# A graph network of four layers: setup loads in another order, five gathers fewer at the end of each edge pass, and layer-norm squares of the last stage on ScalarE

## The edit

- In the setup, `dst`, `src`, edge types and edge weights are loaded in five parts in place of three. The five small loads of the neighbouring batches' indices move from SyncE's queue to ScalarE's, with a semaphore of their own, and VectorE converts them after the scan. The load of the features moves behind the weights on ScalarE's queue, and is waited for in the next block.
- In the next block, the five VectorE operations on each group of windows are split into parts of 4 and 3 blocks.
- In all five edge passes the last batch gathers 3 tiles in place of 8. The last four batches (in the fifth pass, the last iteration) are unrolled behind the loop.
- In the node stage after the third pass, ScalarE makes the root of the layer norm ahead of the relu of a later group.
- In the last node stage, the squares of both layer norms are made by ScalarE into two buffers; VectorE centres in one step, and takes up the variance a step later, behind one reduction and the next product.

```diff
--- before.py
+++ after.py
@@ -37,6 +37,7 @@
 PAD_NODE = NPAD - 1
+LAST_TILES = -(-(N_EDGES - (NQ - 1) * EB) // P)
 SLOTS = 4
@@ -250,6 +251,7 @@
         iota_items = sb(edges_ctx, "iota_items", [P, NI], i32)
+        s_x = sem(edges_ctx, "s_x")
         full = N_EDGES // EB - QH
@@ -282,6 +284,7 @@
         s_dst = sem(inner, "s_dst")
+        s_near = sem(inner, "s_near")
         s_ew = sem(inner, "s_ew")
@@ -307,11 +310,16 @@
-            return [(lambda t: t[:, 0, :], a[0:QH * EB].rearrange("(q e) -> q e", e=EB)),
-                    (lambda t: t[0:full, 1, :], a[QH * EB:(QH + full) * EB].rearrange("(q e) -> q e", e=EB)),
-                    (lambda t: t[full:full + 1, 1, 0:rest], a[(QH + full) * EB:N_EDGES].rearrange("(q e) -> q e", q=1))]
+            cuts = (0, 96, QH), (0, 96, full)
+            parts = []
+            for h in range(HALVES):
+                for q0, q1 in zip(cuts[h], cuts[h][1:]):
+                    parts.append((lambda t, h=h, q0=q0, q1=q1: t[q0:q1, h, :],
+                                  a[(h * QH + q0) * EB:(h * QH + q1) * EB].rearrange("(q e) -> q e", e=EB)))
+            parts.append((lambda t: t[full:full + 1, 1, 0:rest], a[(QH + full) * EB:N_EDGES].rearrange("(q e) -> q e", q=1)))
+            return parts
+        EDGE_PARTS = 5
         CONSTANTS = 17
@@ -357,15 +365,6 @@
                     sp.dma_start(part(dst_i), a).then_inc(s_dst, 16)
-                sp.wait_ge(s_pad, 4)
-                last = ins["dst"][0:(2 * QH - 1) * EB].rearrange("(q e) -> q e", e=EB)
-                with nc.allow_non_contiguous_dma(reason="one index per batch"):
-                    sp.dma_start(prev_i[1:QH, 0:1], last[0:QH - 1, EB - 1:EB]).then_inc(s_dst, 16)
-                    sp.dma_start(prev_i[0:QH, 1:2], last[QH - 1:2 * QH - 1, EB - 1:EB]).then_inc(s_dst, 16)
-                    sp.dma_start(next_i[0:QH, 0:1], last[1:QH + 1, 0:1]).then_inc(s_dst, 16)
-                    sp.dma_start(next_i[0:QH - 2, 1:2], last[QH + 1:2 * QH - 1, 0:1]).then_inc(s_dst, 16)
-                    sp.dma_start(next_i[QH - 2:QH - 1, 1:2], ins["dst"][(2 * QH - 1) * EB:(2 * QH - 1) * EB + 1][None, :]).then_inc(s_dst, 16)
                 sp.wait_ge(s_pad, 5)
@@ -391,10 +390,15 @@
-                act.wait_ge(s_dst, 16 * 8)
-                act.wait_ge(s_pad, 2)
-                act.dma_start(X[:, 0:NB - 1, :], ins["x"][0:(NB - 1) * P, :].rearrange("(h l) d -> l h d", l=P)).then_inc(s_rest, 16)
-                act.dma_start(X[0:N_NODES - (NB - 1) * P, NB - 1, :], ins["x"][(NB - 1) * P:N_NODES, :]).then_inc(s_rest, 16)
+                act.wait_ge(s_pad, 4)
+                last = ins["dst"][0:(2 * QH - 1) * EB].rearrange("(q e) -> q e", e=EB)
+                with nc.allow_non_contiguous_dma(reason="one index per batch"):
+                    act.dma_start(prev_i[1:QH, 0:1], last[0:QH - 1, EB - 1:EB]).then_inc(s_near, 16)
+                    act.dma_start(prev_i[0:QH, 1:2], last[QH - 1:2 * QH - 1, EB - 1:EB]).then_inc(s_near, 16)
+                    act.dma_start(next_i[0:QH, 0:1], last[1:QH + 1, 0:1]).then_inc(s_near, 16)
+                    act.dma_start(next_i[0:QH - 2, 1:2], last[QH + 1:2 * QH - 1, 0:1]).then_inc(s_near, 16)
+                    act.dma_start(next_i[QH - 2:QH - 1, 1:2], ins["dst"][(2 * QH - 1) * EB:(2 * QH - 1) * EB + 1][None, :]).then_inc(s_near, 16)
                 act.wait_ge(s_pad, 7)
@@ -402,8 +406,9 @@
                     act.dma_start(a, b).then_inc(s_wts, 16)
-                act.wait_ge(s_rest, 16 * 8)
-                act.wait_ge(s_wts, 16 * len(loads(w2_raw)))
+                act.dma_start(X[:, 0:NB - 1, :], ins["x"][0:(NB - 1) * P, :].rearrange("(h l) d -> l h d", l=P)).then_inc(s_x, 16)
+                act.dma_start(X[0:N_NODES - (NB - 1) * P, NB - 1, :], ins["x"][(NB - 1) * P:N_NODES, :]).then_inc(s_x, 16)
+                act.wait_ge(s_rest, 16 * 2 * EDGE_PARTS)
                 nc.scalar.copy(src_f[:], src_i[:])
@@ -448,10 +453,7 @@
                 link(V.memset(far[0:1, 0:1], -1.0))
-                dve.wait_ge(s_dst, 16 * 8)
-                link(V.tensor_copy(next_f[:], next_i[:]))
-                link(V.tensor_copy(prev_f[:], prev_i[:]))
+                dve.wait_ge(s_dst, 16 * EDGE_PARTS)
                 V.tensor_copy(dst_f[:], dst_i[:]).then_inc(s_dstwin, 1)
@@ -469,10 +471,13 @@
                 link(TT(same[:, :, 1:EB], dst_f[:, :, 1:EB], dst_f[:, :, 0:EB - 1], ALU.is_equal))
-                dve.wait_ge(s_ew, 48)
+                dve.wait_ge(s_ew, 16 * EDGE_PARTS)
                 link(V.tensor_tensor_scan(running_w[:].rearrange("q h e -> q (h e)"), same[:].rearrange("q h e -> q (h e)"),
                                           ew_f[:].rearrange("q h e -> q (h e)"), 0.0, ALU.mult, ALU.add))
+                dve.wait_ge(s_near, 16 * 5)
+                link(V.tensor_copy(next_f[:], next_i[:]))
+                link(V.tensor_copy(prev_f[:], prev_i[:]))
                 link(TT(link_q[:], dst_f[:, :, 0], prev_f[:], ALU.is_equal))
@@ -645,6 +650,8 @@
+                act.wait_ge(s_x, 32)
                 def step(g, i, k, first):
@@ -717,15 +724,21 @@
                     dve.wait_ge(w_got[k], (i + 1) * (16 * GROUP))
-                    nodes = node_f[:, bass.ds(g * GROUP, GROUP)][:, :, None].to_broadcast([P, GROUP, P])
-                    TT(cmp[:], window[:, k, :, 0:P], nodes, ALU.is_equal).then_inc(w_chain, 1)
-                    dve.wait_ge(w_chain, g * 3 + 1)
-                    TT(window[:, k, :, P:2 * P], cmp[:], window[:, k, :, P:2 * P], ALU.mult).then_inc(w_chain, 1)
-                    TT(window[:, k, :, 0:P], window[:, k, :, 0:P], nodes, ALU.is_le).then_inc(w_chain, 1)
-                    dve.wait_ge(w_chain, g * 3 + 3)
-                    V.reduce_sum(upto[:, bass.ds(g * GROUP, GROUP)], window[:, k, :, 0:P], AX.X)
-                    V.reduce_sum(deg[:, bass.ds(g * GROUP, GROUP)], window[:, k, :, P:2 * P], AX.X).then_inc(w_taken, 1)
+                    parts = (0, 4), (4, GROUP)
+                    for a, z in parts:
+                        nodes = node_f[:, bass.ds(g * GROUP + a, z - a)][:, :, None].to_broadcast([P, z - a, P])
+                        TT(cmp[:, a:z, :], window[:, k, a:z, 0:P], nodes, ALU.is_equal).then_inc(w_chain, 1)
+                    for n, (a, z) in enumerate(parts):
+                        nodes = node_f[:, bass.ds(g * GROUP + a, z - a)][:, :, None].to_broadcast([P, z - a, P])
+                        dve.wait_ge(w_chain, g * 6 + n + 1)
+                        TT(window[:, k, a:z, P:2 * P], cmp[:, a:z, :], window[:, k, a:z, P:2 * P], ALU.mult).then_inc(w_chain, 1)
+                        TT(window[:, k, a:z, 0:P], window[:, k, a:z, 0:P], nodes, ALU.is_le).then_inc(w_chain, 1)
+                    for n, (a, z) in enumerate(parts):
+                        dve.wait_ge(w_chain, g * 6 + 2 * n + 4)
+                        V.reduce_sum(upto[:, bass.ds(g * GROUP + a, z - a)], window[:, k, a:z, 0:P], AX.X)
+                        last = V.reduce_sum(deg[:, bass.ds(g * GROUP + a, z - a)], window[:, k, a:z, P:2 * P], AX.X)
+                    last.then_inc(w_taken, 1)
                     dve.wait_ge(w_taken, g + 1)
@@ -879,6 +892,15 @@
+        def over_batches_but_last(engine, work):
+            skewed(engine, [(0, work)], first_at=SLOTS, total=NQ - SLOTS, unrolled=SLOTS)
+            for n in range(NQ - SLOTS, NQ):
+                work(n, n // SLOTS, n % SLOTS, False)
+        def tiles_gathered(n):
+            return LAST_TILES if isinstance(n, int) and n == NQ - 1 else QT
         def block_pass(tag, table, gathered, sums, weighted=False, types=None, squares=False, learn=False,
@@ -921,11 +943,11 @@
                             settled(pool)
-                            for u in range(QT):
+                            for u in range(tiles_gathered(n)):
                                 nc.gpsimd.indirect_dma_start(
                                     msg[:, k, u, 0:gathered], None, table,
                                     bass.IndirectOffsetOnAxis(idx[:, k, u:u + 1], 0)).then_inc(gathered_rows[k], 16)
-                        skewed(pool, [(0, gather)], first_at=SLOTS, total=NQ, unrolled=SLOTS)
+                        over_batches_but_last(pool, gather)
@@ -941,7 +963,7 @@
                                 nc.scalar.copy(msg[:, k, :, gathered:gathered + R], type_hot[:, bass.ds(n * QT, QT), :])
-                            act.wait_ge(gathered_rows[k], (i + 1) * (16 * QT))
+                            act.wait_ge(gathered_rows[k], i * (16 * QT) + 16 * tiles_gathered(n))
                             if weighted:
@@ -949,7 +971,7 @@
                             last.then_inc(batch_ready, 1)
-                        skewed(act, [(0, batch)], first_at=SLOTS, total=NQ, unrolled=SLOTS)
+                        over_batches_but_last(act, batch)
@@ -1416,7 +1438,7 @@
                         layernorm_root(act, var, rooted, g, v[:], rv[:])
-                    skewed(act, [(0, take_turned), (1, relu), (3, root_of)])
```

(38 more changed lines are left out.)

## The computation

```python
def _layernorm(x): ...            # over the last axis, eps 1e-5, no scale and shift
edge_index = jnp.stack([src, dst])                       # 200000 edges, sorted by dst
x = _layernorm(x + _L0_gnn_ref(x, edge_index, edge_weight, ...))   # 3 GCN convolutions, then [x, x4] @ lw + lb
x = _layernorm(x + _L1_gnn_ref(x, edge_index))           # std deviation of the neighbours
x = _layernorm(x + _L2_gnn_ref(x, edge_index, ...))      # linear of (x_i, x_j - x_i), batch norm, leaky relu, mean
x = _layernorm(x + _L3_gnn_ref(edge_index, edge_type_9, x, weights, biases))
...
def gcn_conv(x, w, b, row, col, ew, n):
    h = x @ w
    deg = jax.ops.segment_sum(ew, col, num_segments=n)
    dinv = jnp.where(deg > 0, jax.lax.rsqrt(deg), 0.0)
    norm = dinv[row] * ew * dinv[col]
    out = jax.ops.segment_sum(norm[:, None] * h[row], col, num_segments=n)
    return out + b
...
# _L3: 9 relations in two directions, only the last layer's weights reach the output
T = jnp.einsum('ne,reo->rno', embeddings, weights[l])
m0 = T[rel0, idx0] + biases[l][rel0]
m1 = T[rel1, idx1] + biases[l][rel1]
s = jax.ops.segment_sum(jnp.concatenate([m0, m1]), d, num_segments=N)
hidden = jnp.where(cnt[:, None] > 0, s / jnp.maximum(cnt, 1.0)[:, None], 0.0)
```

## Where the time went without the edit

| what | value |
|---|---|
| median of 3 runs | 11640.62 us (11632.36 to 11643.64) |
| the profiled execution | 11638.99 us, span 11637.0 us |
| busy: PE, DVE, ACT, POOL | 6675.9, 5207.9, 1847.8, 8063.0 us |
| share of the span: PE, DVE, ACT, POOL | 57%, 45%, 16%, 69% |
| mean granted TensorE clock | 0.608 |
| window gathers of the second block (L671) | 0.95 to 1.83 us each; the last group's reduction (L728) ends at 285.8 us |

### Profiler output for the unedited kernel

How to read it: one execution, slowest core, us unless ns; L and a number is a source line. 1 busy time by engine, 2 the same in 40 slices (tenths; PEclk the granted TensorE clock), 3 DMA queues, 4 the chain that set the end, 5 groups by cost and what they waited for, 6 DMA issues and landing times. The chain is left out here.

```text
span 11637.0 us, 171809 instructions
## 1 busy us (share of the span) xinstructions
PE 6675.9 (57%) x33618; PEld 5236.3 (45%) x33619; DVE 5207.9 (45%) x18753; ACT 1847.8 (16%) x7478; POOL 8063.0 (69%) x8346
## 2 busy tenths in 40 slices
PE   3455555578877775555555444444446565655656
PEld 3455555455555555555555444444433232223533
DVE  4433333377777762222223322222243333336979
ACT  2111111111111111111111000000010000001223
POOL 4777777677777767777775677777767777773055
PEclk7555555577777775555555666666655656565578
DMA  2111111100000010000000111111123333336920
GB/s 74 33 33 33 33 33 33 31 7 7 7 7 7 7 11 13 13 13 13 13 13 14 27 26 26 26 26 26 26 65 104 104 104 104 105 105 196 327 73 14
DMA packets 566275, 560.96 MB, mean 48 GB/s; under 512 B 254309, under 2 KB 332969, under 8 KB 566208
## 3 DMA queue, kind: packets, MB, share of 16 engines
q1 hardware_dynamic: 295258, 379.97, 9.8%
q0 software_dynamic: 264416, 174.74, 9.6%
q10 hardware_dynamic: 6534, 5.48, 0.2%
HBM read 332.32 MB, written 227.19 MB: 48 GB/s over the span
## 5 line engine op out<-in xcount | busy, mean ns | idle before, releaser
L925 POOL DMA_INDIRECT p4msg<-table,p4idx x1568 | 1507.0, 961 | 615.4 <-issue 477.5
L925 POOL DMA_INDIRECT p2msg<-table16b,p2idx x1568 | 1502.7, 958 | 514.1 <-issue 477.6
L925 POOL DMA_INDIRECT p3msg<-table,p3idx x1568 | 1492.7, 952 | 525.7 <-issue 477.5
L925 POOL DMA_INDIRECT p1msg<-table,p1idx x1568 | 1495.3, 954 | 505.2 <-issue 477.4
L1647 POOL DMA_INDIRECT e_msg<-table_q,e_idx x1568 | 1494.1, 953 | 488.8 <-issue 477.5
L1036 PE MATMUL p1acc<-p1msg,p1hot 128*128 x4736 | 1047.4, 389 | 953.6 <-ACT p1msg L947 798.0
L1036 PE MATMUL p3acc<-p3msg,p3hot 128*128 x4736 | 1050.3, 402 | 945.2 <-ACT p3msg L947 945.2
L1036 PE MATMUL p4acc<-p4msg,p4hot 128*128 x4736 | 940.0, 386 | 1071.9 <-ACT p4msg L950 1071.2
L1036 PEld LDWEIGHTS p1acc<-p1msg,p1hot 128*128 128x128 f32 x4736 | 1024.8, 331 | 976.8 <-issue 976.8
L1036 PEld LDWEIGHTS p3acc<-p3msg,p3hot 128*128 128x128 f32 x4736 | 1024.9, 331 | 971.1 <-issue 971.1
L1036 PEld LDWEIGHTS p4acc<-p4msg,p4hot 128*128 128x128 f32 x4736 | 895.2, 294 | 1116.8 <-issue 1116.8
(11 more groups left out here) (472 smaller groups left out, 10376.9 us busy)
## 6 DMA issues: line engine op xcount, KB each, us to landing
node_at_edge<-p1zeros SPq DMA_DIRECT2D x196, 256.0 KB
at_edge<-node_at_edge SPq DMA_DIRECT2D x196, 256.0 KB
messages<-hid SPq DMA_DIRECT2D x196, 256.0 KB, 2.3
segment_matrices<-e_seg SPq DMA_DIRECT2D x196, 256.0 KB, 2.2
f_hid<-messages SPq DMA_DIRECT2D x196, 256.0 KB
f_seg<-segment_matrices SPq DMA_DIRECT2D x196, 256.0 KB, 3.9
prefix<-f_sum SPq DMA_DIRECT2D x196, 256.0 KB, 3.9
p1msg<-table,p1idx POOLq DMA_INDIRECT x1568
```

What stands on the lines that cost most here:

```text
L925: nc.gpsimd.indirect_dma_start(msg[:, k, u, 0:gathered], None, table, bass.IndirectOffsetOnAxis(idx[:, k, u:u + 1], 0)).then_inc(gathered_ ...
```

## Forecast, written ahead of the run

It took GpSimd's gathers to pace the edge passes, and priced other stages by their own bounds: gathers 27, setup 25, root 17, squares 20, windows 0. Sum 89 us off 11,640.6 gives 11,552 us, range 11,518 to 11,592.

## Measured

The kernel now needs 1.3% less time.

The changed kernel takes 11,489.55 us (median of 4 runs, 11,487.08 to 11,492.44), the kernel before beside it 11,637.03 us (4 runs, 11,632.36 to 11,643.64). The ratio is 0.9873 with a 95% interval of 0.9856 to 0.9890: 147.5 us, or 1.3%, faster. The forecast was 11,552 us, and its range went down to 11,518 us.

What follows compares the result with a forecast made beforehand.

Steps and rivals of the forecast that it cites:

- Setup: Setup: with features queued behind weights and indices, the scan starts near 25 us, not 50.42; 25 us of a possible 30 to 35.
- ScalarE's two conversions: Setup: ScalarE still has to issue everything ahead of its two casts; no separate size given.
- Windows in two parts: Second block: the window step split in two parts gains 0.
- the same work under GpSimd's gathers: Second block: reason given for 0 gain, the split window step does the same work while GpSimd gathers.
- Root ahead of the relu: Node stage after third pass: VectorE's 14 waits for the root, 30.1 us, fall to about 0.9 us each; 17 us gained.
- Five gathers fewer in five passes: Edge passes: 5 unhidden gathers of 1.28 us go from each pass, 32 us, less unrolling; 27 us gained.
- the unrolling: Edge passes: leaving the loops for four unrolled batches may cost about 1 us each.
- Squares on ScalarE: Last stage: 28 squares, 30.6 us, leave VectorE; part is waiting behind GpSimd and moves to a neighbour; 20 us gained.
- the danger: Last stage: ScalarE waiting for centering starves TensorE and GpSimd, 4.2 us per square, 118 us lost, 11,690 us; slower: chance 0.02.
- waiting for products: Last stage: 84.5 us of ScalarE's idle time was said to be this, leaving room for the squares.

## Afterwards

### Why the prediction was wrong

The main cause of the measured 147.5 us is the setup, which became 58.1 us shorter; and 50.8 of these come from one thing, the number of rows in a DMA. With the edge loads put back to three parts (98, 97 and 1 rows) and all else as changed, the second block started at 98.1 us in place of 47.3; with only the 97 rows cut into 96 and 1, and the 98 left whole, it started at 47.2. A load of 98 rows of 4 KB ran at up to 271 GB/s, one of 97 rows at 21 to 29 GB/s. Four arrays have such a load, and with all four whole the two queues that issued them moved 25 to 28 GB/s together.

The Trainium skill has the rule for this, on the page "DMA: Bandwidth & Descriptors", section "Why a DMA increments its semaphore by 16 and not by 1": a DMA is spread over the largest number of engines up to 16 that divides the size of its slowest dimension. By it 97 rows, a prime, go to one engine, 98 to 14 and 96 to 16. The trace agrees: a busy share below a tenth of the 16 engines and about a tenth of the rate for 97 rows, and no loss in the setup for 98. Which engines carried them the traces here do not show.

Point by point:

- **Setup, forecast 25 us, measured 58.1.** This is the step that failed. The prediction put the late edge weights down to the order of the loads, with the features ahead on the other queue; it gave the cutting of the loads into parts no term at all, and held 30 to 35 us for the most that could be won. The order alone, without the new parts, gave 7.3 us; with the new parts and the features ahead of sources and types again, the block started at 48.9 us, almost as early as without. The gain was also sized on the wrong path. The scan moved by 30.1 us, near what was expected, but the block had to wait for ScalarE's two conversions, which the prediction named and did not price: the last one started at 102.73 us, behind the slow loads of sources, types and what was queued after them, and the block 0.8 us behind its end; after the change it started at 42.85 us. The sign was in the trace of before: the destinations, 0.8 MB asked for at 3 us, and the few indices queued behind them were awaited until 24 us, before any feature was requested.
- **Windows in two parts, forecast 0, measured 9.4.** The step "the same work under GpSimd's gathers" failed: VectorE's operations held the gathers up. Made whole again they brought back 7.7 us, and in one group the gathers that met them took 1.55 and 1.82 us in place of 1.23 and 1.37. Each ended 0.81 to 0.85 us behind the comparison or product during which it had started; under a reduction a gather took 0.95 us. The Trainium skill's page "SBUF — State Buffer", section "SBUF: two separate sides", says that VectorE and GpSimd share a pair of ports, and that a VectorE instruction with two inputs in SBUF and a GpSimd instruction that reads SBUF have it one at a time, each for its whole length. The trace agrees for the gathers: held up by the comparisons and the product, which have two inputs, and not by the reductions, which have one. The other way round it differs: VectorE's product took 1.09 us with a gather under way and 1.09 us in the last group, when no gather was left.
- **Root ahead of the relu, forecast 17 us, measured 26.4.** The mechanism was right, the size too small: 0.9 us were left for each wait in the sum, and 0.27 us (3.8 us in 14) were left in fact. With the order alone undone in this stage, it went from 90.4 to 116.9 us.
- **Five gathers fewer in five passes, forecast 27 us (32 less 5 for the unrolling), measured 34.8 between the two profiles.** Executions with the same passes lie up to 27 us apart, so that 27 and 34.8 can't be told apart. Over all profiles, five without these gathers and two with them, the passes differ by 21 us in the mean, and the time from the first to the last gather by 29 us, near the 32 us of the sum. The work behind the last gather became 3 to 12 us longer, which the prediction left out. With all gathers back and the loops still unrolled the passes took 9,981.8 us against 9,983.9 (one execution each), so no cost of the unrolling is seen, but one of 5 us would not be seen either.
- **Squares on ScalarE, forecast 20 us, measured 21.3.** Right with its reason, that part of a square's time was waiting behind GpSimd and would move to a neighbour: the squares took 30.6 us on VectorE, and 9.6 us of this moved to the scaling of the variance behind them. Both wait for GpSimd's addition of 128x576 elements and not for its gathers: a scaling that starts under the addition ends 0.03 to 0.04 us behind it, and 23 of the 28 scalings start there after the change, 13 before it. The waits for ScalarE's squares, named as the danger at about 4.2 us for each of 28, are 2.1 us in all. A small slip: of the 84.5 us of ScalarE's idle time that were called waiting for products, 77.1 were that.

The sum missed by 60.4 us of span (149.4 against 89): 33.1 in the setup, 9.4 in the windows, 9.4 in the root, 7.8 in the passes and 1.3 in the last stage, with 0.6 lost elsewhere. All the errors but the last lie on one side. The direction was right, and the range was too narrow because it took the setup's bound as known.

### What to carry to other kernels

Look at the rate and not only at the order when a load is late: a stretch in which the DMA engines move a tenth of their usual rate points at the load in flight, and its number of rows is the first thing to look at. Here cutting 97 rows into 96 and 1 was worth 50.8 us of setup, cutting 98 rows nothing, and the reordering alone 7.3. Ask also what ends a stage: an earlier scan is worth no more than the engine that finishes last allows. Where GpSimd's gathers set the pace, VectorE's comparisons and products beside them are not free, and shorter ones cost less; its reductions cost nothing here.

### What the hardware showed that was not expected

- A slow load holds its queue: with the 97-row loads whole, the issue of sources and types on ScalarE's queue took 50.4 us in place of 3.3 us, and the slow loads of SyncE's and ScalarE's queues moved 25 to 28 GB/s in all, no more than one alone.
- A VectorE operation on 128x7 elements took 0.17 us in most groups and 0.73 us in the same place once the square ahead of it was gone. It now starts while GpSimd adds two halves of 128x576 elements, and ends 0.03 us behind that addition, wherever in the addition it starts. A square of 128x448 elements that starts there ends 0.48 us behind it, 1.82 us in all in place of 0.61.
- A gather that starts under a VectorE comparison or product of 128x384 to 128x896 elements ends 0.81 to 0.85 us behind it; under a reduction of the same size it takes the 0.95 us that it takes alone.
- The five passes of identical code took between 9,949.1 and 9,976.2 us in five executions, with the clock granted to TensorE at 0.605 to 0.608 throughout; what moves them stays open.
